# Dividing attention values in the transposed domain, 64-row mask matmuls, a reordered norm chain, and earlier zeros for V

## What was changed

- The attention values are no longer multiplied by a spread and transposed inverse: the sums and values are transposed together in blocks of 32, the values divided there, two groups of four heads share one tile, and one transpose brings both back. The spreading transpose, the multiplication of 333 columns and the addition that joined two groups are gone.
- The causal mask is added by two 64-row matmuls for each head (constants `eye`, `causal` in two halves) instead of one 111-row matmul.
- Inverse roots are taken jointly: mixer tile 1 with attention tile 0, attention tile 1 with 2. The DVE and POOL orders of the norm chain change, and PE has one projection of the second chunk ahead of tile 2's columns.
- V's zeros and ones are written by POOL right behind the gather.

```diff
-            g.memset(identb[:, :], 0.0).then_inc(s["consts_ready"], 1)
-            g.memset(causal[:, :], 0.0).then_inc(s["consts_ready"], 1)
             g.memset(ident_h[:, :], 0.0).then_inc(s["consts_ready"], 1)
-            pool.wait_ge(s["consts_ready"], 4)
-            for m in (ident, identb, ident_h):
+            pool.wait_ge(s["consts_ready"], 2)
+            for m in (ident, ident_h):
                 g.affine_select(out=m[:, :], in_=m[:, :], compare_op=ALU.not_equal, fill=1.0, base=0,
                                 pattern=[[-1, P]], channel_multiplier=1).then_inc(s["consts_ready"], 1)
-            g.affine_select(out=causal[:, :], in_=causal[:, :], compare_op=ALU.is_ge, fill=MASKED, base=0,
-                            pattern=[[-1, QT]], channel_multiplier=1).then_inc(s["consts_ready"], 1)
             g.memset(nhalf[:, :], -0.5)
             g.memset(half[:, :], 0.5).then_inc(s["consts_ready"], 1)
+            g.memset(eye[:, :, :], 0.0).then_inc(s["mask_consts"], 1)
+            g.memset(causal[:, :, :], 0.0).then_inc(s["mask_consts"], 1)
+            pool.wait_ge(s["mask_consts"], 2)
+            for r in ROWS:
+                g.affine_select(out=eye[r, :, :], in_=eye[r, :, :], compare_op=ALU.not_equal, fill=1.0, base=0,
+                                pattern=[[F, 2], [-1, QT]], channel_multiplier=1).then_inc(s["mask_consts"], 1)
+                g.affine_select(out=causal[r, :, :], in_=causal[r, :, :], compare_op=ALU.is_ge, fill=MASKED, base=0,
+                                pattern=[[F, 2], [-1, QT]], channel_multiplier=1).then_inc(s["mask_consts"], 1)
+            pool.wait_ge(s["mask_consts"], 6)
...
             pool.wait_ge(s["loaded_tok"], 16)
             g.indirect_dma_start(emb_sb[:, :], None, emb, bass.IndirectOffsetOnAxis(tok_sb[:, 0:1], 0)) \
                 .then_inc(s["gathered"], 16)
-            def biased_input(t):
-                pool.wait_ge(s["loaded_xf"], 16)
-                pool.wait_ge(s["loaded_rows"], 16)
-                g.tensor_tensor(xfb[:, t, :], xf[:, t, :], rows_sb[:, 0, :], ALU.add).then_inc(s["xfb_ready"], 1)
-            def gate(t, c):
-                pool.wait_ge(s["den_inverse"], CH * t + c + 1)
-                r = slice(P * t, P * t + P)
-                g.tensor_tensor(gd[:, c, r], rden[:, c, r], sg[:, c, r], ALU.mult).then_inc(s["gate_by_den"], 1)
-            def inverse_root(name, t, count, ve, rs):
-                rows = TILES[t][1]
-                pool.wait_ge(s[name + "_eps"], count)
-                g.tensor_tensor(rs[0:rows, t:t + 1], ve[0:rows, t:t + 1], nhalf[0:rows, 0:1], ALU.pow) \
-                    .then_inc(s[name + "_rstd"], 1)
-            biased_input(0)
-            pool.wait_ge(s["sg_ready"], 1)
-            gate(0, 0)
-            gate(0, 1)
-            gate(1, 0)
-            gate(1, 1)
-            biased_input(1)
-            inverse_root("mix", 0, 1, ve_m, rs_m)
-            pool.dma_start(wgu_sb[:, :, :, :], wgu).then_inc(s["loaded_ffw"], 16)
-            pool.wait_ge(s["text_step"], 2)
-            g.tensor_tensor(selx[:, :, :], resid[0:T, 2, :].rearrange("p (k w f) -> p k w f", k=2, w=2)[:, :, 0, :],
-                            smx[:, :].unsqueeze(2).to_broadcast([T, 2, F]), ALU.subtract).then_inc(s["text_shifted"], 1)
-            inverse_root("mix", 1, 2, ve_m, rs_m)
-            pool.dma_start(wd_sb[:, :, :], wd).then_inc(s["loaded_ffw"], 16)
-            for t in range(3):
-                inverse_root("att", t, t + 1, ve_a, rs_a)
             g.memset(V[:, :, :, :], 0.0).then_inc(s["zeros_ready"], 1)
             pool.wait_ge(s["zeros_ready"], 1)
             for b in range(2):
                 g.memset(V.rearrange("p t (c b j) w -> p t c b j w", b=2, j=4)[:, :, :, b, :, HD * (1 - b)], 1.0) \
                     .then_inc(s["zeros_ready"], 1)
...
+            def inverse_roots(n):
+                pool.wait_ge(s["eps_ready"], n + 1)
+                a, b = STEPS[n]
+                g.tensor_tensor(rs_x[:, a:b], ve_x[:, a:b], nhalf[:, 0:b - a], ALU.pow).then_inc(s["rstd_ready"], 1)
...
+            biased_input(0)
+            pool.wait_ge(s["sg_ready"], 1)
+            gate(0, 0)
+            gate(0, 1)
+            biased_input(1)
+            gate(1, 0)
+            gate(1, 1)
+            inverse_roots(0)
+            pool.wait_ge(s["text_step"], 2)
+            g.tensor_tensor(selx[:, :, :], resid[0:T, 2, :].rearrange("p (k w f) -> p k w f", k=2, w=2)[:, :, 0, :],
+                            smx[:, :].unsqueeze(2).to_broadcast([T, 2, F]), ALU.subtract).then_inc(s["text_shifted"], 1)
+            pool.dma_start(wgu_sb[:, :, :, :], wgu).then_inc(s["loaded_ffw"], 16)
+            inverse_roots(1)
+            pool.dma_start(wd_sb[:, :, :], wd).then_inc(s["loaded_ffw"], 16)
+            inverse_roots(2)
...
+            def add_eps(n, mix_count, att_count):
+                dve.wait_ge(s["mix_aggr"], mix_count)
+                if att_count:
+                    dve.wait_ge(s["att_aggr"], att_count)
+                a, b = STEPS[n]
+                v.tensor_scalar(ve_x[:, a:b], mv_x[:, a:b, 1], EPS, None, ALU.add).then_inc(s["eps_ready"], 1)
...
+            invert(0, 0)
+            invert(0, 1)
+            average(0, 0)
+            dve.wait_ge(s["loaded_text"], 48)
+            dve.wait_ge(s["gathered"], 16)
+            v.scalar_tensor_tensor(out=xe_x1[:, 0, 0, :], in0=emb_sb[:, :], scalar=float(F) ** 0.5, in1=pos_sb[:, :],
+                                   op0=ALU.mult, op1=ALU.add).then_inc(s["text_step"], 1)
+            average(0, 1)
+            invert(1, 0)
+            invert(1, 1)
             average(1, 0)
+            mix_sums(0)
+            mix_moments(0)
             average(1, 1)
+            add_eps(0, 1, 0)
             gain(0)
             dve.wait_ge(s["text_act"], 2)
             v.tensor_reduce(smx[:, :], xe_x1[:, :, 0, :], axis=AX.X, op=ALU.max).then_inc(s["text_step"], 1)
             shift(0)
-            dve.wait_ge(s["mixout_mm"], 2)
-            mix.sums(1, mixed(1))
-            dve.wait_ge(s["resid_ready"], 1)
-            att.sums(0, resid[:, 0, :])
-            mix.moments(1, 2)
-            att.moments(0, 1)
-            mix.add_eps(1, 2)
-            att.add_eps(0, 1)
-            gain(1)
+            mix_sums(1)
+            att_sums(0)
             dve.wait_ge(s["text_act"], 3)
             v.tensor_reduce(ssum[:, :], selx[:, :, :], axis=AX.X, op=ALU.add).then_inc(s["text_step"], 1)
-            shift(1)
+            mix_moments(1)
+            att_moments(0)
+            add_eps(1, 2, 1)
+            gain(1)
             dve.wait_ge(s["text_step"], 3)
             v.reciprocal(srec[:, :], ssum[:, :]).then_inc(s["text_step"], 1)
-            att.apply(0, 1, resid[:, 0, :], xln)
-            dve.wait_ge(s["resid_ready"], 2)
-            att.sums(1, resid[:, 1, :])
-            att.moments(1, 2)
-            att.add_eps(1, 2)
-            dve.wait_ge(s["text_act"], 6)
-            att.sums(2, resid[0:T, 2, :])
-            att.moments(2, 3)
-            att.add_eps(2, 3)
-            att.apply(1, 2, resid[:, 1, :], xln)
-            att.apply(2, 3, resid[0:T, 2, :], xln)
+            shift(1)
+            att_apply(0)
+            att_sums(1)
+            att_sums(2)
+            att_moments(1)
+            att_moments(2)
+            add_eps(2, 2, 3)
+            att_apply(1)
+            att_apply(2)
...
-            def gather_sums(g):
+            def turn(g):
                 dve.wait_ge(s["pv_mm"], g + 1)
-                v.transpose(denT[:, :], WV[g][:, 0:32 * SB]).then_inc(s["norm_steps"], 1)
+                if g >= 2:
+                    dve.wait_ge(s["weighed"], g - 1)
+                v.transpose(turned[:, g % 2, :, :], WV[g][:, 0:32 * SB].rearrange("p (b c) -> p b c", c=32)) \
+                    .then_inc(s["sums_turned"], 1)
             def invert_sums(g):
-                dve.wait_ge(s["norm_steps"], 3 * g + 1)
-                v.reciprocal(denr[:, g % 2, :, g % 2],
-                             denT[:, :].rearrange("p (b c) -> p b c", c=32)[:, :, HD * (1 - g % 2)]) \
-                    .then_inc(s["norm_steps"], 1)
-            def spread_inverses(g):
-                dve.wait_ge(s["norm_steps"], 3 * g + 2)
-                v.transpose(scale[:, :], denr[:, g % 2, :, :].unsqueeze(3).to_broadcast([P, SB, 2, HD])) \
-                    .then_inc(s["norm_steps"], 1)
-            def normalise(g):
-                dve.wait_ge(s["norm_steps"], 3 * g + 3)
-                for r in (slice(0, S),) if g < GROUPS - 1 else LAST_HEADS:
-                    v.tensor_tensor(oh[:, g, r], scale[:, r], WV[g][:, r], ALU.mult).then_inc(s["normed"], 1)
-            def join(g, r, count):
-                dve.wait_ge(s["normed"], count)
-                v.tensor_tensor(oh[:, g, r], oh[:, g, r], oh[:, g + 1, r], ALU.add).then_inc(s["joined"], 1)
+                dve.wait_ge(s["sums_turned"], g + 1)
```

(144 more changed lines are left out.)

16 lines of the change are left out of this document (8 added, 8 removed).

## What the kernel has to compute

```python
def reference(x, x_txt, ...):                       # per core: 256 image rows, 77 text rows, width 256
    # mixer (image rows): ekv, ew = exp(k), exp(w_bias * local_mask)
    y = sigmoid(q) * (ew @ (exp(k) * v)) / (ew @ exp(k))
    h = y @ out_w + out_b + flatten(x)
    h = (h - mean(h)) * rsqrt(var(h) + 1e-5) * ln_g + ln_b
    # text rows: embedding * 8 + position, causal conv, two softmax-weighted tables
    h = concat([h, text(x_txt)], axis=1)            # 333 rows
    # attention: layernorm, q, k, v, 16 heads of 16, causal softmax, output projection
    xn = layernorm(h)
    scores = (q @ k.T) * 16 ** -0.5                 # per head, -inf above the diagonal
    h = h + softmax(scores) @ v @ o_proj.T
    # ffn: layernorm, 768 hidden, silu(gate) * up, down
    return h + ffn(layernorm(h))
```

## Baseline

| | |
|---|---|
| time, median of 3 runs | 80.41 us (80.15 to 81.28) |
| the profiled execution: time, span | 79.82 us, 78.1 us |
| spans of the 8 cores | 77.2 to 78.1 us |
| granted TensorE clock | 0.993 to 1.0 |
| PE busy | 68.4 us (88%) x564 |
| DVE busy | 54.7 us (70%) x140 |
| ACT busy | 33.0 us (42%) x78 |
| POOL busy | 32.1 us (41%) x88 |
| chain that ended last | PE 64%, DVE 15%, POOL 7%, ACT 6%, issue 4% |

### Profiler output for the unedited kernel

The page is one execution under the profiler, slowest core; times in us unless marked ns, Lnnn a source line. Parts: engine busy times, 40 slices in busy tenths (PEclk is TensorE's granted clock), DMA queues, the critical chain, the costliest instruction groups (busy, mean ns, idle before and its releaser), DMA issues.

```text
span 78.1 us, 1606 instructions; the slowest of 8 cores (77.2 to 78.1 us)
## 1 busy us (share of the span) xinstructions
PE 68.4 (88%) x564; PEld 43.9 (56%) x564; DVE 54.7 (70%) x140; ACT 33.0 (42%) x78; POOL 32.1 (41%) x88
## 2 busy tenths in 40 slices
PE   5969999956784999999999999699999999999930
PEld 2337389843243975983544365343576367677910
DVE  3716447997787174874977879978997985965850
ACT  0720679112211145144975674648500067754400
POOL 5540034393749000311258567667600610573400
PEclk9999999999999999999999999999999999999999
DMA  0889818946999201001101100000000000000004
GB/s 1 174 191 290 222 41 242 409 154 78 186 168 136 49 12 37 16 19 36 45 21 38 31 24 0 0 8 0 0 8 0 0 0 0 0 0 0 0 7 167
DMA packets 3965, 5.49 MB, mean 70 GB/s; under 512 B 1117, under 2 KB 2806, under 8 KB 3958
## 3 DMA queue, kind: packets, MB, share of 16 engines
q1 hardware_dynamic: 3262, 3.78, 16.4%
q0 software_dynamic: 320, 1.20, 9.6%
q10 hardware_dynamic: 376, 0.43, 2.8%
HBM read 5.73 MB, written 0.34 MB: 78 GB/s over the span
## 4 chain that ended last, share of the span: by engine, by line
PE 64%; DVE 15%; POOL 7%; ACT 6%; issue 4%; DVEq 0%; ACTq 0%; POOLq 0%
PE banks L1112 7%; PE banks L798 7%; PE banks L992 6%; PE banks L881 6%; PE banks L1131 4%; PE banks L957 4%; PE banks L948 4%; PE banks L1010 4%; DVE rden L544 3%; PE banks L981 3%; ACT probs L472 3%; DVE mx L659 3%; PE banks L810 3%; PE banks L821 2%; DVE xln L581 2%
## 5 line engine op out<-in xcount | busy, mean ns | idle before, releaser
L659 DVE TENSOR_REDUCE mx<-banks 111x2 f32<-111x222 f32 (+2 forms) x24 | 13.8, 612 | 4.6 <-PE banks L957 4.2
L472 ACT ACTIVATE probs<-banks 128x666 f32<-128x666 f32 (+2 forms) x24 | 11.0, 509 | 4.5 <-PE banks L981 4.4
L364 POOL TENSOR_SCALAR_AFFINE_SELECT probs<-probs 128x256 f32<-128x256 f32 (+1 forms) x24 | 8.9, 386 | 6.1 <-ACT probs L472 6.1
L798 PE MATMUL banks<-const-bfloat16-1.0 128*128 128x512 bf16 x26 | 8.3, 457 | 0.8 <-PEq L1205 0.8
L371 POOL TENSOR_TENSOR hTl<-hh,hTh 128x333 f16<-128x333 f32 x5 | 4.0, 805 | 6.6 <-ACT hTh L495 6.4
L881 PE MATMUL banks<-xlnT,wqkv_sb 128*128 128x128 f32 (+1 forms) x48 | 6.1, 277 | 0.0
L881 PEld LDWEIGHTS banks<-xlnT,wqkv_sb 128*128 128x128 f32 x48 | 5.7, 192 | 0.5 <-ACT xlnT L428 0.5
L348 POOL TENSOR_SCALAR mhl<-mx 111x6 f16<-111x6 f32 x8 | 2.1, 259 | 9.4 <-DVE mx L659 9.2
L992 PE MATMUL banks<-probs,V 128*32 128x333 f32 (+2 forms) x96 | 5.8, 345 | 0.0
L1112 PE MATMUL banks<-xfl,wgu_sb 128*128 128x333 f16 x20 | 5.8, 306 | 0.0
L1112 PE MATMUL banks<-xfh,wgu_sb 128*128 128x333 f16 x20 | 5.8, 305 | 0.0
(11 more groups left out here) (145 smaller groups left out, 144.1 us busy)
## 6 DMA issues: line engine op xcount, KB each, us to landing
wqkv_sb<-in_wqkv_t SPq DMA_DIRECT2D x1, 768.0 KB, 4.1
wgu_sb<-in_wgu POOLq DMA_DIRECT2D x1, 768.0 KB, 7.4
sel_sb<-in_select SPq DMA_DIRECT2D x1, 512.0 KB, 5.2
rows_sb<-in_rows SPq DMA_DIRECT2D x1, 384.0 KB, 6.2
wd_sb<-in_wd POOLq DMA_DIRECT2D x1, 384.0 KB, 7.2
xs<-in_x_mix SPq DMA_DIRECT2D x2, 128.0 KB, 2.6
wb_sb<-in_wbt ACTq DMA_DIRECT2D x1, 256.0 KB, 5.1
xf<-in_x_flat SPq DMA_DIRECT2D x1, 256.0 KB, 6.6
```

Of the source, the lines that this page charges most:

```text
L364: g.affine_select(out=blk, in_=blk, compare_op=ALU.is_ge, fill=0.0, base=0, pattern=[[0, 2], [1, rows]], channel_multiplier=-1).then_inc(s ...
L472: a.activation(probs[0:rows, pr, :, QOFF[kt]:QOFF[kt] + QW[kt]], pair[0:rows, :].rearrange("p (e w) -> p e w", e=2)[:, :, off:off + QW[kt] ...
L659: last = v.tensor_reduce(mx[0:QT, pr, t, :], both[:, :, off:off + QT * (t + 1)], axis=AX.X, op=ALU.max)
L798: mm(dst, ones[:, 0:P], ones, start=True, stop=True)
```

## A guess before measuring

Bound by a serial DVE and POOL chain in the layernorms and by PE in attention, DVE close behind. 1.9 + 0.45 + 0.5 + 0.1 = 2.95 us gave 77.5 us, discounted to 77.8 us, range 76.8 to 79.1 us.

## Measured

The edit saved 3.7% of the run time.

The kernel after took 77.14 us (median of 4, 77.02 to 77.46) against 80.31 us before: a ratio of 0.963, 95% interval 0.958 to 0.968; the medians are 3.2 us apart. (The 80.41 us of the time table further up are the median of three of the same four runs.) The profiled execution took 77.46 us; its slowest core has a span of 75.7 us, its cores lie between 73.7 and 75.7 us (medians of the two dies 74.5 and 74.4 us) at granted clocks of 0.974 to 1.0.

A forecast was written before the change was run, and what follows sets the result against it.

The forecast's parts named there:

- the first two terms: Ahead of the first scores: early V zeros take back 1.0 us, reordered norm chain with paired roots about 0.9 us.
- the last two: Attention: 64-row masks save 0.5 us; the new division saves the 0.45 us spreading transpose and 0.1 us at the end.
- The way to the other side that was named: Start of the kernel: early zeros also hold up the mixer, 81.5 us; slower by over 2% had chance 0.02.
- The step: Layernorm chain: tile 1's input bias ahead of its gates and paired roots remove two of three DVE idle times, 0.9 us.
- The rival: Attention masks: 32 added matmuls cost PE 0.05 us weight load each, 1.6 us, ending at 79.5 us; within 2%, chance 0.15.
- DVE's shorter tail: End of attention: DVE's division about 0.6 us shorter, only 0.1 us counting because PE's output projection is busy.
- The discount: Whole kernel: waits for ACT's exp or POOL's maxima catch some of the gain, so 77.5 us becomes 77.8 us.

## Looking back

### Why the prediction was right, and where its terms were off

The forecast was 77.8 us, and faster; the time was 77.14 us. There was no single main cause: the 3.2 us are the sum of four gains that were all named, the 64-row masks (1.0 us), the zeros moved away from the last normalisation (0.9 us), the division in the transposed domain (0.7 us) and the new norm chain (0.7 us). Each was measured by itself. The measure is the distance from DVE's first inversion in the mixer to the end of the last result, the median of the 8 cores, which leaves out how late the mixer starts; it was 64.64 us before and 61.47 us after:

| part | forecast | measured | by |
|---|---|---|---|
| V's zeros moved away from the last normalisation | 1.0 us | 0.88 us | put into the kernel before alone |
| norm chain in another order, joint roots | 0.9 us | 0.66 us | taken out of the kernel after |
| 64-row masks | 0.5 us | 1.01 us | taken out of the kernel after |
| values divided in the transposed domain | 0.45 + 0.1 us | 0.69 us | taken out of the kernel after |
| sum | 2.95 us | 3.24 us, against 3.17 us measured together | |

The four add up to what the whole shows within 0.1 us. The two largest, the masks and the zeros, make 1.9 of the 3.2 us. That the forecast sum lies only 0.3 us from the measured one is in part luck: the first two terms were 0.36 us too high, the last two 0.65 us too low. By the medians of the times alone the parts look smaller (1.1 us for the zeros, and 0.65, 0.4 and 0.25 us for masks, norm chain and division, against 77.13 to 77.14 us), and add up to 2.4 us only; but these medians hold the start of the mixer, which varied by over 3 us between cores, and the intervals of the times can't rank the last three.

- **The zeros: right, for the reason given.** The 77-row normalisation took 1.44 us beside POOL's 1.37 us of zeros and 0.41 us without them, with everything else as before. The way to the other side that was named, early zeros that hold up the mixer, did not come: with the zeros moved alone, the second tile's mixer statistics began 7.51 us behind the first inversion against 7.44 us, and DVE's work beside the zeros kept its duration. (The 81.5 us forecast for that case had no working, and 77.8 us and 1.6 us for the weight loads are 79.4 us, not 79.5 us.)
- **The norm chain: the gain at DVE was hit by luck, and PE got less of it.** The step said that two of three idle times of DVE (0.52 us for the mixer's second product, 0.58 and 0.44 us for roots) would go, 0.9 us. Against the kernel with the old norm chain the last normalisation did end 0.92 us earlier. But of the three only the first went; the two waits for roots became 0.40 and 0.85 us, so the three together shrank by 0.3 us. The rest came from two waits that the step did not name, 0.46 us for POOL's gate and 0.16 us for the mixer's first product, into which other work was moved. Moreover, 0.92 us is the end of tile 2. Tile 1, whose root now waits for tile 2's statistics, came only 0.38 us earlier, and PE starts on tile 1: the first queries came 0.46 us earlier, the first keys in the form that the scores need 0.58 us. With the last joint root parted, tile 2 came 0.48 us later and the first queries only 0.02 us, so tile 2 is not what they wait for. The error was to take the gain at the instruction that had ended last before, and not to ask which one ends last afterwards.
- **The masks: the mechanism was right, its size was half.** (64-row masks stay in the row count of the scores around them, where a 111-row mask makes PE change twice.) The forecast saw that a change between 64 and 111 rows costs PE about 0.1 us, but counted 0.5 us over 16 masks. It counted what the mask pieces themselves lose. The scores by key behind a mask also got shorter (0.25 to 0.14 us), and four 64-row masks of 111 columns took 0.10 us, not "as much or a little less" than 0.24 us. Twice as many matmuls need not take longer, since the masks of the two heads lie on different halves of the array's rows: two 64-row products of 333 columns took 0.14 us on the chain, as long as a single 128-row product of 333 columns. The rival, 32 more weight loads at 0.05 us each (a price that no row shows), did not come: PE was loading weights for 44.0 us in all against 43.9 us, and its matmuls were busy 2.8 us less.
- **The division: right.** The transpose that spread the inverses, 0.45 us, left the chain: with the old division put back, attention took 0.50 us longer. DVE's shorter tail was worth 0.19 us where 0.1 us was said. The last group's division itself takes 1.83 us of DVE instead of 2.46 us, the 0.6 us that the forecast gave, but PE is busy meanwhile with the residual and the output projection, whose twelve matmuls went from 2.79 to 2.59 us on the chain.
- **The discount was wrong.** 0.3 us were taken off the sum (77.5 to 77.8 us) because waits for ACT's exp or POOL's maxima would come last in its place. ACT's idle time for the scores fell from 4.4 to 3.6 us over the kernel, and the parts add up to the whole. Something was caught only inside two parts: of the norm chain's 0.92 us at DVE 0.66 us arrived, and of the 1.6 us that two changes less for each of 8 pairs would be at the masks, 1.0 us.

### What to carry to other kernels

Price a gap by its cause: an instruction that is long in one place and short in another, with another engine's instruction exactly over it, is worth a move of the other one. Count changes of the row count along PE's order, not the matmuls: twice as many masks were 1.0 us faster because each stayed in the row count of its neighbours. And when a serial chain gets shorter, read again which of its branches ends last; joining two roots saves an instruction and ties the first tile to the second. Read again as well what was only filling a wait: fillers of 0.54 us stand on the chain here, which before ran through DVE at that place.

### What the runs showed of the hardware

- **POOL's zeros hold up one kind of DVE instruction and not another.** Beside the same memset of V, a `TENSOR_SCALAR` from SBUF to SBUF took 1.44 us instead of 0.41 us, but two-input `TENSOR_TENSOR`s kept their 0.29 us. The timeline of the kernel with the zeros moved alone, core 0:

```profile
4.56 1.39 POOL L297 MEMSET V<- 128x1536 f32 x1
...
5.18 0.29 DVE L516 TENSOR_TENSOR bias_rest<-wkvq_sb,bias_parts 64x128 f32<-64x128 f32 x1 [1.41 <-ACT bias_parts L383]
5.51 0.29 DVE L519 TENSOR_TENSOR bias_parts<-wkvq_sb,bias_parts 64x128 bf16<-64x128 f32 x1
```

The Trainium skill, SBUF — State Buffer, section Who interferes with whom, says that a DVE instruction in a 2-port mode, which `tensor_scalar` can enter, and a GpSimd instruction exclude each other for their whole length, while a DVE instruction with two SBUF inputs collides only with GpSimd instructions that read SBUF. Both rows agree in the main: the long one lasted until the memset was over and ended 0.15 us behind it (25.20 against 25.05 us in the kernel before), which is less than its own 0.41 us, and the two-input ones ran undisturbed beside a memset, which reads nothing.

- **The other half of that rule also shows in the kernel after.** Its text step, a two-input DVE instruction of 0.21 us in the kernel before, took 0.51 us when it fell beside a POOL multiplication that reads SBUF (0.44 to 0.52 us on all eight cores, against 0.21 or 0.22 us before); it ended at 13.89 us, POOL's at 13.82 us. It costs next to nothing here, since DVE's next instruction needs that multiplication and began at 13.92 us:

```profile
13.36 0.46 POOL L321 TENSOR_TENSOR gd<-rden,sg 128x128 f32<-128x128 f32 x1 [0.29 <-DVE rden L555]
13.38 0.51 DVE L634 SCALAR_TENSOR_TENSOR resid<-emb_sb,pos_sb 77x64 f32<-77x64 f32 x1
```

- **A root over two columns is not free.** POOL's `pow` took 0.56 us for one column and 0.73 us for two, so the joint root saves 0.4 us of POOL, and only if nobody needs the first column sooner.
- **Two things set how late a core starts, as much as this change does in a part.** On most cores where PE kept its usual pace the first inversion began 2.15 or 2.16 us behind the start of DVE's product `wbm`, which waits for the load of `wb_sb`; these cores began it between 8.7 and 10.6 us. On all 15 cores, of 64 profiled, that began later than 10.7 us, eight of PE's first matmuls in the mixer took 1.4 to 2.0 us instead of 1.08 us. The kernel after, core 6 and core 0:

```profile
9.21 1.63 PE L845 MATMUL banks<-xs,wkvq_sb 64*64 64x256 f32 x8
...
7.36 1.08 PE L845 MATMUL banks<-xs,wkvq_sb 64*64 64x256 f32 x8
```

On core 6 the granted clock was 0.61 from 6.5 to 8.5 us and 0.53 from 8.5 to 10.5 us, on core 0 it was 1.00. But on core 5 the same eight took 1.97 us with a clock listed as 1.00, so the listed clock does not explain every one of them; why PE was slow there stays open.
